# Three of four layer normalisations moved from ScalarE to VectorE, their row scale applied after the products

### Which function is being tuned?

```python
h = jnp.maximum(_layernorm(x, axis=-1), 0.0)      # (x - m) / sqrt(v + eps)
x = x + _L0_gnn_ref(h, adj, ...)   # adj * exp(q k^T), rows divided by their sum, times h Wv
h = jnp.maximum(_layernorm(x, axis=-1), 0.0)
x = x + _L1_gnn_ref(h, adj, w)     # (adj @ h) @ w
h = jnp.maximum(_layernorm(x, axis=-1), 0.0)
x = x + _L2_gnn_ref(h, adj, W)     # relu([h, adj @ h / degree] @ W^T)
h = jnp.maximum(_layernorm(x, axis=-1), 0.0)
x = x + _L3_gnn_ref(h, adj, ...)   # graph attention, two hops, relu(sum of three products)
```

### What was edited?

The norms of layers 1 to 3 leave ScalarE. VectorE computes relu(x - mean) from the statistics, with no scale. GpSimd still makes rstd for these layers, but the third step, -mean*rstd, is left for the norm of the next graph's first layer alone. The scale rstd of a row is applied where products of that row leave PSUM (or, in layer 1, where h is split): ScalarE's copies become activations with a per-partition scale, VectorE's differences become scalar_tensor_tensor with the same scale. The exponential `esi` is now taken from the scaled copy r3 in SBUF, not from PSUM, and after it. The orders of the steps of all engines are new. The diff, without the tables that map letters to functions:

```diff
@@ -60,44 +60,44 @@
 
 
 
-FIRST_LAYER_PE = ("S0 J0 S1 J1 J2 S2 J3 S3 J4 J5 W0 J6 S4 S5 W1 W2 W3 J7 S6 S7 W4 S8 S9 W5 W6 W7 S10 S11 W8 W9 S12 S13 "
-                  "W10 S14 S15 W11 W12 a0 a1 a2 W13 W14 W15")
-FIRST_LAYER_ACT = ("R0 E0 R1 E1 P0 R2 R3 A0 A1 R4 R5 E2 P1 E3 R6 P2 A2 P3 E4 E5 P4 R7 E6 P5 P6 E7 A3 P7 A4 E8 E9 P8 A5 "
-                   "P9 E10 A6 E11 P10 P11 E12 N0 B0 N1 B1 E13 P12 N2 N3 B2 E14 P13 P14 B3 E15 P15 A7")
-FIRST_LAYER_DVE = ("R0 R1 M0 M1 L0 R2 R3 A0 R4 M2 A1 M3 L1 L2 A2 L3 R5 M4 M5 L4 R6 M6 L5 R7 L6 M7 A3 A4 L7 M8 M9 x0 L8 "
-                   "x1 x2 L9 M10 s0 s1 x3 M11 L10 A5 A6 s2 L11 M12 L12 s3 B0 M13 B1 M14 B2 L13 L14 M15 B3 L15 A7")
-
-BLOCKS_PE = ("b0 b1 b2 a3 c4 d4 d5 c5 c6 d6 c7 d7 b3 f4 P0 P1 f5 f6 P2 P3 e4 e5 T0 e6 e7 f7 T1 J0 T2 P4 P5 J1 J2 "
-             "T3 P6 P7 J3 T4 F0 F1 T5 J4 F2 F3 T6 T7 J5 F4 J6 J7 F5 F6 F7")
-BLOCKS_ACT = ("N4 N5 B4 N6 B5 B6 N7 B7 A0 A1 n0 n1 H0 A2 A3 n2 H1 H2 n3 R0 H3 R1 n4 R2 n5 H4 H5 n6 R3 n7 R4 H6 H7 "
-              "R5 R6 R7")
-BLOCKS_DVE = ("x4 s4 x5 s5 x6 x7 s6 B4 s7 B5 B6 B7 A0 A1 X0 X1 S0 X2 S1 S2 X3 S3 H0 A2 A3 H1 H2 X4 R0 X5 S4 S5 H3 "
-              "R1 X6 R2 S6 X7 S7 H4 H5 R3 H6 R4 R5 H7 R6 R7")
-
-
-
-
-WEIGHTS_PE = ("O4 O5 T0 T1 O6 T2 J0 J1 T3 I0 O7 J2 T4 J3 T5 G0 I1 I2 I3 J4 T6 J5 G1 T7 J6 G2 I4 I5 J7 G3 I6 I7 G4 "
-              "G5 V0 G6 G7 V1 V2 V3 V4 V5 V6 V7")
-WEIGHTS_ACT = ("N0 N1 H0 H1 N2 N3 R0 R1 H2 H3 N4 N5 R2 H4 H5 R3 N6 C0 R4 H6 N7 E0 H7 R5 R6 G0 G1 R7 W0 C1 E1 E2 G2 "
-               "G3 W1 E3 W2 G4 W3 G5 G6 E4 E5 W4 W5 G7 E6 E7 W6 W7 K0 K1 K2 K3")
-WEIGHTS_DVE = ("X0 S0 X1 S1 X2 X3 S2 S3 H0 H1 X4 X5 S4 S5 X6 H2 H3 R0 S6 X7 H4 H5 S7 R1 R2 R3 R4 H6 H7 P0 R5 R6 R7 "
-               "W0 P1 P2 W1 P3 W2 W3 P4 P5 W4 W5 D0 Y0 P6 P7 W6 Y1 Y2 Y3 W7")
-WEIGHTS_POOL = "N0 N1 N2 N3 N4 N5 N6 N7 S0 S1 S2 K4 S3 K5 K6 K7 S4 S5 S6 S7 B0 B1"
-
-FIRST_PE = "M0 M1 T0 b0 T1 b1 c0 o0 T2 T3 c1 T4 t0 t1 +J0 T5 +J1 +S0 +J2 +J3 T6 T7 +S1 t2 t3 +S2"
-FIRST_ACT = "N0 N1 H0 N2 N3 H1 N4 H2 H3 H4 t0 N5 t1 +R0 N6 N7 +R1 +A0 H5 H6 H7 +R2 +R3 +E0 +E1 t2 t3"
-FIRST_DVE = ("S0 S1 S2 S3 S4 S5 S6 S7 M0 M1 C0 B0 H0 H1 G0 H2 H3 V0 t0 t1 +R0 H4 +R1 H5 H6 H7 +M0 +M1 t2 +R2 +R3 "
+FIRST_LAYER_PE = ("J0 J1 S0 J2 S1 S2 S3 J3 J4 W0 S4 W1 J5 J6 S5 W2 W3 S6 J7 S7 S8 W4 W5 S9 W6 W7 S10 W8 S11 S12 W9 S13 "
+                  "W10 S14 W11 W12 S15 a0 W13 W14 W15 a1 a2")
+FIRST_LAYER_ACT = ("R0 R1 A0 E0 E1 R2 P0 R3 P1 R4 E2 A1 E3 P2 R5 E4 P3 A2 E5 R6 A3 E6 P4 P5 R7 P6 A4 E7 E8 P7 P8 E9 E10 "
+                   "P9 P10 E11 P11 E12 A5 P12 B0 E13 B1 P13 E14 A6 E15 P14 P15 A7 B2 B3")
+FIRST_LAYER_DVE = ("R0 R1 M0 M1 R2 L0 R3 L1 R4 A0 M2 A1 M3 L2 L3 A2 R5 M4 R6 M5 M6 L4 L5 R7 A3 L6 M7 L7 M8 A4 L8 x0 x1 "
+                   "M9 M10 L9 s0 n0 s1 M11 L10 x2 x3 n1 M12 A5 L11 B0 s2 L12 M13 L13 s3 B1 M14 M15 n2 L14 L15 A6 n3 A7 "
+                   "B2 B3")
+
+BLOCKS_PE = ("b0 b1 b2 a3 c4 d4 d5 c5 d6 c6 c7 d7 b3 f4 P0 P1 P2 P3 f5 f6 T0 e4 T1 e5 e6 e7 f7 T2 J0 T3 J1 P4 P5 "
+             "J2 P6 P7 J3 T4 F0 T5 T6 F1 F2 J4 T7 J5 F3 F4 J6 J7 F5 F6 F7")
+BLOCKS_ACT = "B4 B5 B6 B7 A0 A1 H0 H1 A2 A3 H2 H3 R0 R1 R2 H4 R3 H5 H6 H7 R4 R5 R6 R7"
+BLOCKS_DVE = ("x4 s4 n4 x5 x6 B4 s5 n5 s6 x7 s7 n6 n7 B5 B6 B7 A0 A1 X0 X1 S0 N0 S1 N1 H0 X2 X3 S2 S3 N2 N3 A2 H1 "
+              "H2 A3 R0 H3 X4 X5 S4 N4 S5 N5 X6 R1 R2 X7 S6 N6 H4 R3 S7 N7 H5 H6 H7 R4 R5 R6 R7")
+
+
+
+
+WEIGHTS_PE = ("O4 O5 T0 T1 O6 O7 T2 T3 J0 J1 J2 J3 I0 I1 I2 T4 T5 G0 T6 I3 J4 J5 G1 I4 I5 T7 J6 G2 J7 G3 I6 G4 I7 "
+              "G5 G6 G7 V0 V1 V2 V3 V4 V5 V6 V7")
+WEIGHTS_ACT = ("H0 H1 H2 H3 R0 R1 R2 H4 H5 R3 H6 G0 C0 R4 R5 H7 E0 R6 G1 W0 R7 G2 G3 C1 E1 E2 W1 W2 E3 E4 E5 W3 G4 "
+               "W4 G5 G6 G7 W5 E6 E7 W6 W7 K0 K1 K2 K3")
+WEIGHTS_DVE = ("X0 X1 X2 S0 S1 S2 N0 N1 X3 N2 S3 H0 H1 X4 X5 N3 X6 S4 H2 S5 H3 S6 N4 N5 N6 R0 H4 H5 X7 R1 R2 S7 N7 "
+               "H6 H7 R3 P0 R4 R5 W0 R6 R7 P1 P2 W1 W2 P3 P4 W3 P5 W4 W5 P6 P7 W6 W7 D0 Y0 Y1 Y2 Y3")
+WEIGHTS_POOL = "N0 N1 N2 N3 N4 N5 N6 N7 S0 S1 S2 S3 K4 K5 K6 S4 K7 S5 S6 S7 B0 B1"
+
+FIRST_PE = "M0 M1 T0 b0 b1 c0 T1 o0 c1 T2 +J0 T3 +J1 T4 T5 t0 t1 +J2 +J3 T6 +S0 T7 +S1 t2 t3 +S2"
+FIRST_ACT = "N0 N1 N2 N3 H0 H1 N4 H2 N5 H3 H4 +R0 N6 N7 +R1 t0 t1 +R2 +R3 H5 H6 H7 +A0 +E0 +E1 t2 t3"
+FIRST_DVE = ("S0 S1 S2 S3 S4 S5 S6 M0 M1 C0 B0 S7 G0 H0 V0 H1 H2 H3 H4 +R0 +R1 t0 t1 +R2 +R3 H5 H6 H7 +M0 +M1 t2 "
              "t3")
-FIRST_POOL = "N0 N1 W0 N2 N3 W1 W2 W3 W4 b0 b1 b2 b3 b4 b5 b6 b7 K0"
+FIRST_POOL = "N0 W0 N1 N2 N3 W1 W2 W3 W4 K0 b0 b1 b2 b3 b4 b5 b6 b7"
 EARLY_PE, EARLY_ACT, EARLY_DVE = ({step[1:] for step in order.split() if step[0] == "+"}
                                   for order in (FIRST_PE, FIRST_ACT, FIRST_DVE))
 
 
-LAST_PE = "E0 E1 E2 T0 T1 E3 F4 F5 T2 T3 F6 F7 T4 T5 O4 T6 T7 O5 t0 t1 O6 O7 t2 t3"
-LAST_ACT = "K4 N0 N1 N2 K5 K6 N3 K7 H0 H1 H2 H3 N4 N5 H4 H5 N6 N7 H6 H7 t0 t1 t2 t3"
-LAST_DVE = ("S0 K0 K1 K2 K3 D4 S1 D6 S2 Y4 Y5 S3 Y6 Y7 S4 H0 H1 S5 H2 S6 S7 H3 H4 H5 H6 H7 X0 X1 X2 X3 t0 t1 X4 "
-            "X5 X6 X7 t2 t3")
+LAST_PE = "E0 E1 E2 E3 T0 T1 F4 F5 T2 F6 T3 F7 O4 T4 T5 O5 T6 T7 O6 t0 t1 O7 t2 t3"
+LAST_ACT = "N0 K4 K5 K6 N1 K7 N2 H0 N3 H1 H2 N4 H3 N5 N6 N7 H4 H5 H6 H7 t0 t1 t2 t3"
+LAST_DVE = ("K0 K1 K2 S0 K3 D4 S1 S2 S3 D6 Y4 Y5 S4 Y6 Y7 H0 H1 S5 S6 H2 H3 S7 H4 H5 X0 H6 H7 X1 X2 X3 t0 t1 X4 "
+            "X5 X6 t2 X7 t3")
 
 
 def gnn_program(nc, x_d, adjT_d, Wq_d, Wk_d, bq_d, bk_d, WvT_d, bv_d, w1_d, w2_d,
...
@@ -177,7 +177,7 @@
         bn = sb("bn", [P, NB, 6])
         mv = sb("mv", [P, NB, 2])
         ve = sb("ve", [P, NB])
-        rstd = sb("rstd", [P, NB])
+        rstd = sb("rstd", [P, 2, NB])
         nmr = sb("nmr", [P, NB])
         neg = sb("neg", [P, NB])
         minus_half = sb("minus_half", [P, 1])
...
@@ -367,14 +367,16 @@
 
             def rstds(i, l, j):
 
-                q = l * NB + j + 1
+                q, own = l * NB + j + 1, l == NEXT
                 pool.wait_ge(mv_done, i * LNS + q)
                 gp.tensor_scalar(ve[:, j:j + 1], mv[:, j, 1:2], LN_EPS, 1.0, ALU.add, ALU.mult).then_inc(ve_done, 1)
                 pool.wait_ge(ve_done, i * LNS + q)
-                gp.tensor_tensor(rstd[:, j:j + 1], ve[:, j:j + 1], minus_half[:], ALU.pow).then_inc(rstd_done, 1)
-                pool.wait_ge(rstd_done, i * LNS + q)
-                gp.tensor_scalar(nmr[:, j:j + 1], mv[:, j, 0:1], rstd[:, j:j + 1], -1.0,
-                                 ALU.mult, ALU.mult).then_inc(nmr_done, 1)
+                gp.tensor_tensor(rstd[:, int(own), j:j + 1], ve[:, j:j + 1], minus_half[:],
+                                 ALU.pow).then_inc(rstd_done, 1)
+                if own:
+                    pool.wait_ge(rstd_done, i * LNS + q)
+                    gp.tensor_scalar(nmr[:, j:j + 1], mv[:, j, 0:1], rstd[:, 1, j:j + 1], -1.0,
+                                     ALU.mult, ALU.mult).then_inc(nmr_done, 1)
 
             def own3(i, c):
 
...
@@ -395,11 +397,11 @@
                 gp.tensor_scalar(ve[:, n], mv[:, n, 1], LN_EPS, 1.0, ALU.add, ALU.mult).then_inc(ve_done, count)
                 gp.tensor_scalar(neg[:, n], mv[:, n, 0], -1.0, 1.0, ALU.mult, ALU.mult).then_inc(neg_done, count)
                 pool.wait_ge(ve_done, k.stop)
-                gp.tensor_tensor(rstd[:, n], ve[:, n], minus_half[:].broadcast_to([P, count]),
+                gp.tensor_tensor(rstd[:, 1, n], ve[:, n], minus_half[:].broadcast_to([P, count]),
                                  ALU.pow).then_inc(rstd_done, count)
                 pool.wait_ge(neg_done, k.stop)
                 pool.wait_ge(rstd_done, k.stop)
-                gp.tensor_tensor(nmr[:, n], neg[:, n], rstd[:, n], ALU.mult).then_inc(nmr_done, count)
+                gp.tensor_tensor(nmr[:, n], neg[:, n], rstd[:, 1, n], ALU.mult).then_inc(nmr_done, count)
 
             pool.wait_ge(bq_loaded, 16)
             gp.tensor_copy(wq_raw[:, :, D], bq_raw[:]).then_inc(bq_placed, 1)
...
@@ -473,15 +475,15 @@
             def norm(i, l, j):
 
                 q = l * NB + j + 1
-                act.wait_ge(nmr_done, i * LNS + q)
+                act.wait_ge(nmr_done, (i + l // NEXT) * NB + j + 1)
                 before, k = divmod(q - 1 - HRING, NB)
-                if before == 1:
-                    act.wait_ge(rlo_done, i * LNS + q - HRING)
-                elif before >= 0:
+                if before >= 0:
                     act.wait_ge(tr_done, tr_at(i, before, k) + 1)
-                src = x_in if l in (0, NEXT) else x
-                sc.activation(h[:, (q - 1) % HRING], src[:, j], ACT.Relu, bias=nmr[:, j:j + 1],
-                              scale=rstd[:, j:j + 1]).then_inc(h_done, 1)
+                sc.activation(h[:, (q - 1) % HRING], x_in[:, j], ACT.Relu, bias=nmr[:, j:j + 1],
+                              scale=rstd[:, 1, j:j + 1]).then_inc(h_done, 1)
+
+            def scaled(out, src, j):
+                return sc.activation(out, src, ACT.Identity, scale=rstd[:, 0, j:j + 1])
 
             def ht(i, l, j):
                 act.wait_ge(tr_done, tr_at(i, l, j) + 1)
...
@@ -490,7 +492,8 @@
 
```

(60 more changed lines are left out.)

### Where does the old version spend its time?

The page is one execution under the profiler, slowest core; times in us unless marked ns, Lnnn a source line. Parts: engine busy times, 40 slices in busy tenths (PEclk is TensorE's granted clock), DMA queues, the critical chain, the costliest instruction groups (busy, mean ns, idle before and its releaser), DMA issues.

```text
span 1517.7 us, 27376 instructions
## 1 busy us (share of the span) xinstructions
PE 1506.1 (99%) x10268; PEld 1393.2 (92%) x10268; DVE 1000.8 (66%) x2318; ACT 789.9 (52%) x1649; POOL 421.1 (28%) x892
## 2 busy tenths in 40 slices
PE   7999999999999999999999999999999999999999
PEld 6889999899998999989998899988999899998999
DVE  5855767567675676746767476774766648676484
ACT  4634746356463564545645365453745537455381
POOL 6232142322323223222322223132241322503221
PEclk9999999999999999999999999999999999999999
DMA  4210312103111031110221112220112201221021
GB/s 140 84 56 1 112 43 70 56 3 110 57 56 57 15 98 57 56 57 20 94 70 48 51 42 72 70 77 22 55 58 70 98 1 58 68 72 57 1 74 38
DMA packets 54978, 88.79 MB, mean 59 GB/s; under 512 B 3392, under 2 KB 21440, under 8 KB 54848
## 3 DMA queue, kind: packets, MB, share of 16 engines
q1 hardware_dynamic: 54160, 86.52, 17.4%
q10 hardware_dynamic: 688, 0.53, 0.1%
HBM read 78.65 MB, written 8.39 MB: 57 GB/s over the span
## 4 chain that ended last, share of the span: by engine, by line
PE 98%; DVE 1%; DMA 0%; ACT 0%; issue 0%; ACTq 0%; DVEq 0%
PE ps L895 32%; PE ps L897 31%; PE ps L896 31%; PE ps L913 3%; PE ps L1098 0%; DMA wq_raw<-wq_dram 0%; DVE p_work L761 0%; PE ps L869 0%; DVE a_lo L773 0%; DVE p_lo L765 0%; PE ps L883 0%; DVE t_lo L797 0%; PE ps L891 0%; ACTq L471 0%; DVE r_lo L661 0%
## 5 line engine op out<-in xcount | busy, mean ns | idle before, releaser
L895 PE MATMUL ps<-r_hi,a_hi 128*128 128x258 f32 (+1 forms) x1536 | 437.4, 285 | 0.0
L897 PE MATMUL ps<-r_hi,a_lo 128*128 128x258 f32 (+1 forms) x1536 | 432.2, 281 | 0.0
L896 PE MATMUL ps<-r_lo,a_hi 128*128 128x256 f32 x1536 | 432.2, 281 | 0.0
L372 POOL TENSOR_SCALAR ve<-mv 128x1 f32<-128x1 f32 x248 | 56.1, 226 | 985.1 <-DVE mv L648 976.1
L896 PEld LDWEIGHTS ps<-r_lo,a_hi 128*128 128x128 f32 x1536 | 290.4, 189 | 1.9
L895 PEld LDWEIGHTS ps<-r_hi,a_hi 128*128 128x128 f32 x1536 | 289.3, 188 | 2.2
L897 PEld LDWEIGHTS ps<-r_hi,a_lo 128*128 128x128 f32 x1536 | 290.2, 189 | 0.0
L483 ACT ACTIVATE h<-x,nmr,rstd 128x256 f32<-128x256 f32 x192 | 116.9, 609 | 214.9 <-POOL nmr L376 214.9
L652 DVE TENSOR_TENSOR ht_lo<-ps,ht_hi 128x256 fp32r<-128x256 f32 x192 | 77.1, 418 | 142.6 <-ACT ht_hi L488 141.0
L374 POOL TENSOR_TENSOR rstd<-ve,minus_half 128x1 f32<-128x1 f32 x248 | 146.2, 590 | 20.7
L895 PE MATMUL ps<-r_hi,p_hi 128*128 128x258 f32 x512 | 144.7, 283 | 0.8 <-DVE p_lo L765 0.8
(11 more groups left out here) (131 smaller groups left out, 3582.3 us busy)
## 6 DMA issues: line engine op xcount, KB each, us to landing
adj_in<-adjT_dram SPq DMA_DIRECT2D x128, 512.0 KB, 3.7
out_dram<-x SPq DMA_DIRECT2D x15, 512.0 KB, 2.9
x_in<-x_dram SPq DMA_DIRECT2D x7, 1024.0 KB, 5.6
x_in<-x_dram SPq DMA_DIRECT2D x4, 256.0 KB, 5.2
w_raw<-w_dram SPq DMA_DIRECT2D x1, 512.0 KB, 7.7
wk_raw<-wk_dram SPq DMA_DIRECT2D x1, 512.0 KB, 8.3
bk_raw<-bk_dram SPq DMA_DIRECT2D x1, 384.0 KB, 8.8
wk_raw<-wk_dram ACTq DMA_DIRECT2D x1, 256.0 KB, 4.0
```

The source lines that it names most:

```text
L372: gp.tensor_scalar(ve[:, j:j + 1], mv[:, j, 1:2], LN_EPS, 1.0, ALU.add, ALU.mult).then_inc(ve_done, 1)
L895: mm(out, a_hi_, b_hi, start=first, stop=False)
L896: mm(out[:, 0:b_lo.shape[-1]], a_hi_, b_lo, start=False, stop=False)
L897: return mm(out, a_lo_, b_hi, start=False, stop=last)
```

### What were the times without the change?

| | |
|---|---|
| time, median of 3 runs | 1519.91 us (1519.82 to 1520.33) |
| the profiled execution: its time | 1519.55 us |
| its span, first to last instruction | 1517.7 us |
| TensorE busy | 1506.1 us, 99% |
| VectorE busy | 1000.8 us, 66% |
| ScalarE busy | 789.9 us, 52% |
| GpSimd busy | 421.1 us, 28% |
| TensorE idle for the first weights | 7.4 us |
| mean granted TensorE clock | 1.000 |

### What happened to the run time?

About level: a run takes 0.36% more time than it did.

The kernel after takes 1525.47 us (median of 6 runs, 1524.85 to 1526.26) against 1519.87 us before (6 runs beside it): a ratio of 1.0036 with a 95% interval from 1.0026 to 1.0046. It is 5.6 us slower, 0.36%. The range of the prediction ended at 1524.5 us, and it had given a time slower by over 0.2% a chance of 0.28.

The account below looks back on a forecast made before the run. TensorE was taken to bound the kernel almost alone, busy 1506.1 of 1517.7 us. From 1519.9 us, 0 on TensorE and a few tenths of new waits and reordering gave 1520.0 us, range 1517.7 to 1524.5.

Parts of the forecast that it names:

- TensorE bounds the kernel and only waits can move the time: Whole kernel: TensorE, busy 1506.1 of 1517.7 us, keeps the same products and transposes; only its little waiting can be won.
- reordering priced at a few tenths of a microsecond: TensorE's new order: the same work costs 0, plus a few tenths of new waits and reordering at the start.
- one hand-over: Fourth layer, first weights to TensorE: low part ended at 717.30 us, products began at 718.54, a slack of 1.2 us.
- The scaled copies: ScalarE's evictions: 48 per graph get a per-partition scale at about 100 ns each, 4.8 us a graph.
- VectorE's norms outrunning the slack: Fourth layer's weights: TensorE waits about 0.8 us in each of eight graphs, about 1526 us; no chance of its own.
- the added norms and the shorter way by GpSimd to cancel: Before the fourth layer's weights: eight norms add at most 3.3 us to VectorE, GpSimd starts the stage earlier; cancelling inside the slack.
- at most 418 ns: VectorE's 24 added norms of 128x256 per graph, priced like the difference of that size: at most 10.0 us a graph.

### Why was the prediction wrong?

**What held: TensorE bounds the kernel and only waits can move the time.** Before the change TensorE is busy for 1506.1 of 1517.7 us. Nearly all of the loss is waits in front of TensorE at the same two places in each graph, 6.3 us by the starts of its instructions in the kernel after, where the span grew by 6.0 us.

**The step that failed: reordering priced at a few tenths of a microsecond.** The prediction said that TensorE gets the same products and transposes in another order, and put "a few tenths of new waits and reordering at the start" into the sum. In the first 45 us TensorE waited about 1 us less than before, by the starts of its instructions. Behind them the order is the main cause of the loss of 5.6 us. In the fourth layer the new order puts the projections of blocks 0 to 3 directly behind each other, with two PSUM banks for them, so the third waits until both of ScalarE's copies of the first have left its bank. TensorE loses 0.62 us there in each of eight graphs, 5.0 us in all. With one block product (24 products, 2.9 us of TensorE) put between the second projection and the third, and every norm and scale as in the change, the kernel took 1520.15 us where the change takes 1525.47 us. The kernel before, with these projections made adjacent and nothing scaled, shows the gap too: 0.41 us with the slower step behind it, 3.3 us over eight graphs. So of the 5.0 us the order alone makes about two thirds, and the longer scaled copies the rest.

The prediction checked the number of instructions and one hand-over, and not the distance between two uses of one bank. That could be read from the diff and costed from the trace of before. There the last product of the first projection, and the second copy of it, are these, one row from TensorE's timeline and one from ScalarE's:

```profile
144.18 0.29 PE L897 MATMUL ps<-wk_hi,ht_lo 128*128 128x258 f32 x1
```

```profile
144.84 0.38 ACT L513 CAST r_hi<-ps 128x256 fp32r<-128x256 f32 x1
```

From the start of that product to the end of the copy it is 1.04 us (145.22 - 144.18). With the projections adjacent the third one would start 7 x 0.12 = 0.84 us after it. The 0.20 us between them, and the 0.14 us from the end of such a copy to the start that it releases (332.06 to 332.20 in the kernel before with adjacent projections), are the 0.34 us that this kernel lost.

**A second place of the same kind.** The second layer's output products P0 to P3 became adjacent as well, and the third waits for VectorE's read of the first one's bank, 0.16 us a graph. Putting the two block products that stood between the second and the third in the kernel before back there as well took the time from 1520.15 to 1518.96 us.

**The scaled copies: rightly priced, wrongly placed.** The prediction gave a per-partition scale about 100 ns on ScalarE, and added it up as load, 4.8 us a graph on an engine with room. The trace after shows 478 ns for the copies of 128x256 out of PSUM that took 385 ns before, and 0.38 us with a constant factor. The Trainium skill, "ScalarE: Activation LUTs", section "What ACT_TABLE_LOAD costs", states that each such pointer operand adds about 93 ns; the trace agrees (478 - 385 = 93 ns). But two of these copies stand in series between a projection and the next use of its bank. With a constant instead of the row scale in the fourth layer's copies the kernel took 1523.78 us, so the scale makes 1.7 us of the 5.6 us, and only because the order leaves no room: with the block product between the projections, the scaled copies delay nothing there.

**VectorE's norms outrunning the slack: did not happen.** The prediction named as the strongest way to a slower time, about 1526 us, that VectorE's added norms would make TensorE wait for the fourth layer's weights. The time came out near that, for another reason. In the graph that the prediction looked at, the first weights' low part now ended at 719.26 us and the products with them began at 723.65 us, 4.4 us later where before it was 1.2 us; the same 1.2 and 4.4 us stand in all eight graphs. The prediction had expected the added norms and the shorter way by GpSimd to cancel; with the new order the slack grew.

```profile
718.03 1.23 DVE L816 TENSOR_TENSOR a_lo<-a_work,a_hi 128x1024 fp32r<-128x1024 f32 x1 [0.20 <-ACT a_hi L585]
```

```profile
723.65 0.28 PE L923 MATMUL ps<-r_hi,a_hi 128*128 128x258 f32 x1
```

VectorE took 349 ns for the norm where at most 418 ns were assumed; it is 53.8 us busier over the kernel, 6.7 us a graph. With a block product put back at both places it is as busy (1054.2 us) and the kernel takes 1518.96 us, 0.9995 of before (0.9986 to 1.0003).

**What is open in part.** Two of eight graphs show 0.80 us together behind a late load of the adjacency in the first layer. The same two graphs show it in both kernels with block products put back, 1.0 and 1.5 us. The trace tells what the order changed there. Before the change ScalarE's fifth cast of adjacency (`a_hi`) in each graph began 7.0 us after SyncE issued the load of its data, and never waited; after it, it begins 3.4 to 4.1 us after the issue, when the data lands, and ScalarE idles for 0.8 to 1.5 us in each graph. In the second graph, counted from its first product of scores (213.6 us before, 214.9 after), the load goes out 0.8 us later (233.0 and 235.2 us), right behind VectorE's last read of the buffer, and the cast stands 2.5 us earlier (240.0 and 238.8 us). TensorE loses time in two of the three graphs where ScalarE idles longest, 1.5 us. That the place of this cast makes these gaps is likely and not shown: no run moved the cast or the load.

That the moved norms bring no gain fits TensorE having had next to no waits to give back. Before the change the steps between its starts that were longer than usual came to 1.57 us from the 25th microsecond on, all of them before the 45th.

### What carries over to other kernels?

Where TensorE is busy all the time, an order is part of the cost: for every pair of products that share a PSUM bank, compare the work that lies between them with the time that the readers of the bank need, copy after copy, with the time from the last product to the first copy and from the last copy to the next product. An operation added to an eviction (a copy out of PSUM) can cost nothing as load and nearly its full length when the next use of the bank is directly behind: here two copies longer by 0.1 us each made the gap 0.18 us longer. When norms or scales move and the orders are made anew with them, time the new orders apart from the moved work. Here the moved work cost nothing once two places of the order had room, and without that room the kernel lost 5.6 us.

### What did the runs show that I had not expected?

The busy time of TensorE hides waits. Between the starts 142.47 and 143.06 us in the fourth layer of the first graph there are 0.47 us too much, and the profile counts 0.31 us idle. The eight gaps of 0.16 us at the third output product of the second layer show in no list of waits. The distance between starts shows them.

A wait costs more than itself. The product behind a gap is followed 0.19 to 0.20 us later instead of 0.12 us. The same is seen at the first product of the fourth projection, in front of which no gap shows: it starts 0.15 us after the end of the copy that it needs (143.73 to 143.88 us), just as the third one does (142.91 to 143.06). With the shorter copies its slow step is absent. Eight such steps of 0.08 us are 0.6 us. Why the step is longer no run shows.
